# A decoder layer: moved slots for q, k and the first norm, gate magnitudes in PSUM, a down projection begun by halves of rows

## The chip, the core and the metric

One core of a Trainium2 chip. A core has five engines with a queue each: PE (TensorE, matrix products into PSUM; weight loads are shown as PEld), DVE (VectorE), ACT (ScalarE), POOL (GpSimd) and SP (SyncE, which here only issues DMAs). Engines wait for each other through semaphores. Each queue runs in order, so whatever stands behind a waiting instruction waits with it. The metric is device microseconds of one execution. The profile is one execution with its trace.

## What is computed

A post-norm decoder layer on x of 4 batches x 512 rows x 128 columns, in three sublayers, each added to its input and normalised:

```python
x = layernorm(x + attn(x))     # causal attention, 8 heads of 16, one k and v for all heads, then @ Wp + bp
x = layernorm(x + xattn(x, ctx))  # delays from a spectrum: rfft(q), rfft(k), irfft, top 12 delays, weighted shifts of v, @ Wo + bo
x = layernorm(x + ffn(x))
# ffn, quantised throughout; act_qdq divides by max|x| / 32767 over the whole tensor, rounds and multiplies back:
x = act_qdq(x)
up = act_qdq(x @ dequant(w_up).T)
gate = act_qdq(x @ dequant(w_gate).T)
sig = round(sigmoid(gate) * 65536) clipped to 0..65535, / 65536
gate = act_qdq(gate * sig)
o = act_qdq(gate * up)
return o @ dequant(w_down).T   # 128 -> 384 -> 128 columns
```

Each act_qdq needs a maximum over the whole tensor, hence a point at which all batches wait for one number.

## The kernel before, in words

Everything is one program of straight queues, one per engine, written out at build time.

**Attention loop.** Per batch 24 units (3 kinds of key tile x 8 heads), 96 in all. For each unit PE computes scores (line 1161), three units ahead; ACT takes the exponential (line 561); for each four units POOL zeroes what lies above the diagonal (`select`, line 509), and PE multiplies by v (`value_step`, line 1187), two units behind. So that the exponentials stay small, a row maximum is subtracted: PE computes score rows a second time (`max_unit`, line 1205), DVE masks and maximises them (line 784), splits the maximum into three bf16 parts, PE turns them (`max_rows`), ACT copies them to a row and SP sends that row into the stack of q parts. These maxima run some 23 units ahead of their scores.

**Slots.** Everything else of a batch is spread over its 24 units by the tables PE_SLOTS, ACT_SLOTS, DVE_SLOTS and POOL_SLOTS (lines 60 to 105): slot u lists jobs that an engine does at unit u, with the batch counted from the current one (2: two batches ahead; -1: the batch just finished). q and k of batch b + 2 are made in batch b. q is split into three bf16 parts: ACT writes the first (line 583), DVE the rest (824), ACT the second part (647), POOL the third (`q_third`, 469). SP writes the parts to DRAM and reads them back in another layout (`bounce`, line 387): part 2 cannot come back before POOL has made it, and the maxima of batch b + 2 need all of them (line 1216). SP also carries the row maxima: `bounce(2, 2)` and `bounce(3, 4)` send maxima 2 and 4 between the first two parts out and the first part's way back.

The finished batch's first norm: DVE adds and takes statistics (slot 11, line 845), POOL makes 1/std (`inv_std`, slot 11, line 476), DVE normalises (slot 17, line 811, four passes of 128 columns), POOL folds the halves (slot 18) for the spectrum, which PE multiplies in slots 20 to 22 (line 1237).

**Feed-forward, lines 1436 to 1458 on PE.** 12 gate and 12 up matmuls (4 batches x 3 column blocks, 128x512 each) into six PSUM banks in turn; ACT copies each to SBUF (line 722) and takes the signs of gate; DVE takes maxima (1080). A maximum over partitions is turned by PE (`turn_max`, 1421), the gate's after the fourth up matmul. Then for each batch: DVE rounds gate to int16 (1096; ACT for the last batch, 739), ACT takes the sigmoid (744) and the magnitude (745, int16 in place), DVE rounds the sigmoid to uint16 (1106) and multiplies both (`product`, 1083), and POOL multiplies `up` by gate's signs (549). After the next maximum ACT rounds magnitudes of up (752), the product is rounded (DVE batches 0 and 1, ACT 2 and 3), DVE multiplies again (`product` with up16). After the last maximum the result is rounded and signed (`signed`, 1129) and PE multiplies by w_down (1456), a batch at a time; `third_norm` (1138) adds and takes statistics, POOL makes 1/std and a shift, ACT normalises, SP stores a batch at a time; for the last batch ACT and DVE normalise two tiles of 128 rows each.

A `warm_up` is matmuls on a constant tile whose result nobody reads.

## Time and profile before

| | us |
|---|---|
| runs of the kernel before | 252.82 and 258.93, median 255.88 |
| the profiled execution, own time | 254.94 |
| its span, first to last instruction | 253.2 |
| busy: PE 190.3, DVE 191.1, ACT 144.3, POOL 81.9 | of 253.2 |
| mean granted clock of PE | 0.869 |

Busy time is summed over stages with different limits, so it is read stage by stage. The granted clock is 1.0 at 2.4 GHz and 0.5 at 1.2 GHz. Matmul times overlap, a busy PE may still run at half its clock, and idle time of an engine counts only where another waits for it.

### The profile page before, as it was taken

Reading aid. Unit: us, or ns where it says so; the run is one execution under the profiler, and the core shown is the slowest. Engines: PE = TensorE matmul, PEld = TensorE weight load, DVE = VectorE, ACT = ScalarE, POOL = GpSimd, SP = SyncE. Lnnn points to the kernel's source line nnn. Section 1 sums busy time; section 2 is a strip of 40 time slices with the busy share of each in tenths; the row PEclk is TensorE's granted clock in tenths of the full one; section 3 lists DMA queues with packets and bytes.
Section 4 is the critical chain, followed back from the end, with each engine's and each line's share of the span. In section 5 each row is a group of like instructions: output and inputs, shape, how many; then the busy total and the mean of one; then the engine's idle time right before and its main releaser. Section 6 shows DMA issues by size and latency. Waiting matters only on the chain.

```text
span 253.2 us, 3618 instructions
## 1 busy us (share of the span) xinstructions
PE 190.3 (75%) x1099; PEld 101.4 (40%) x1103; DVE 191.1 (75%) x598; ACT 144.3 (57%) x246; POOL 81.9 (32%) x112
## 2 busy tenths in 40 slices
PE   7786799777997799799969998797997401106970
PEld 2342125424553364445625644563443100002970
DVE  5597975994679686887481289968678999898991
ACT  2643636754657176647754210065989992996244
POOL 5002112060133812372167040171002699100183
PEclk9997558997999799999997999889999955555996
DMA  3907401172002610000000000200000000000014
GB/s 77 280 23 146 145 4 41 43 150 94 2 8 80 136 52 5 1 7 2 3 0 0 0 0 7 83 19 0 3 0 1 0 0 0 0 0 0 4 41 124
DMA packets 7364, 10.01 MB, mean 40 GB/s; under 512 B 1017, under 2 KB 5197, under 8 KB 7057
## 3 DMA queue, kind: packets, MB, share of 16 engines
q1 hardware_dynamic: 7089, 9.70, 14.5%
q8 instruction: 9, 0.15, 0.2%
q10 hardware_dynamic: 256, 0.08, 0.2%
q14 instruction: 10, 0.08, 0.1%
HBM read 7.45 MB, written 2.24 MB: 38 GB/s over the span
## 4 chain that ended last, share of the span: by engine, by line
PE 48%; DVE 27%; issue 11%; POOL 5%; DMA 4%; ACT 3%; ACTq 0%; POOLq 0%; DVEq 0%
PE ps L1202 7%; PE ps L1224 6%; PE ps L1444 6%; PE ps L1456 4%; DVE masked L784 4%; DVE early_q L1085 3%; PE ps L1180 3%; PE ps L1237 3%; DVE amax L1080 2%; PE ps L1248 2%; DVE early_x L1106 2%; DVE stats L801 2%; POOL rstd L484 2%; PE ps L1159 2%; DMA qkv<-in_qkv_dram 1%
## 5 line engine op out<-in xcount | busy, mean ns | idle before, releaser
L784 DVE CUSTOM_DVE_ANT_0 masked<-ps,maskf 128x128 bf16<-128x128 f32 (+3 forms) x128 | 57.2, 487 | 20.8 <-PE ps L1224 20.3
L566 ACT ACTIVATE early_p<-ps 128x384 f32<-128x384 f32 (+1 forms) x96 | 47.7, 527 | 33.1 <-PE ps L1180 18.7
L1224 PE MATMUL ps<-kstack,early_q 96*128 96x128 bf16 (+3 forms) x128 | 35.6, 338 | 11.7 <-DVE mpos L784 8.6
L518 POOL TENSOR_SCALAR_AFFINE_SELECT early_p<-early_p 128x512 f32<-128x512 f32 (+1 forms) x24 | 19.0, 793 | 63.0 <-ACT early_p L566 63.0
L1425 PE MATMUL ps<-ident,amax 128*128 128x128 f32 x10 | 3.3, 421 | 29.0 <-DVE amax L1045 29.0
L1202 PE MATMUL ps<-early_p,vaug 128*32 128x512 f32 (+3 forms) x256 | 23.6, 464 | 1.4 <-POOL early_p L518 1.4
L1224 PEld LDWEIGHTS ps<-kstack,early_q 96*128 96x128 bf16 x128 | 11.8, 106 | 31.0 <-DVE mpos L784 21.7
L1180 PE MATMUL ps<-early_q,kstack 99*128 99x512 bf16 (+1 forms) x64 | 23.6, 385 | 0.5 <-ACT early_q L658 0.4
L1444 PE MATMUL ps<-early_z,wT 128*128 128x512 f32 x48 | 21.3, 596 | 2.4 <-ACT early_p L722 1.5
L479 POOL TENSOR_SCALAR veps<-mv 128x4 f32<-128x4 f32 x12 | 4.6, 381 | 56.4 <-DVE mv L804 56.2
L1159 PE MATMUL ps<-warm 128*128 128x512 bf16 x52 | 17.0, 467 | 1.8 <-DVE warm L870 1.5
L549 POOL TENSOR_TENSOR early_p<-early_p,x1b 128x512 f32<-128x512 f32 x6 | 9.7, 1645 | 24.9 <-DVE amax L1080 24.9
L1425 PEld LDWEIGHTS ps<-ident,amax 128*128 128x128 f32 x10 | 2.2, 261 | 31.2 <-DVE amax L1045 30.7
L1444 PEld LDWEIGHTS ps<-early_z,wT 128*128 128x128 f32 x48 | 8.9, 190 | 13.7 <-issue 11.4
L1456 PEld LDWEIGHTS ps<-wT,early_p 128*128 128x128 f32 x96 | 10.8, 192 | 0.6 <-DVE early_p L1136 0.6
L1456 PE MATMUL ps<-wT,early_p 128*128 128x128 f32 x96 | 10.9, 275 | 0.0
L1180 PEld LDWEIGHTS ps<-early_q,kstack 99*128 99x128 bf16 x64 | 6.5, 103 | 10.7 <-ACT early_p L566 5.0
L707 ACT ACTIVATE early_z<-early_x,shiftn,rstd 128x128 f32<-128x128 f32 x14 | 5.8, 482 | 8.6 <-POOL shiftn L491 8.6
L784 DVE DVE_READ_ACCUMULATOR2_ANT mpos<- 128x1 f32 x128 | 10.6, 83 | 0.0
L1085 DVE CUSTOM_DVE_ANT_0 early_q<-early_x 128x1536 f32<-128x1536 int16 x4 | 10.4, 2612 | 0.1
L1237 PE MATMUL ps<-early_x,fold 128*128 128x256 f32 x32 | 9.8, 421 | 0.5 <-DVE fold L982 0.5
L1183 PE MATMUL ps<-early_q,kstack 99*128 99x256 bf16 x32 | 9.7, 306 | 0.5 <-ACT early_p L566 0.5
(190 smaller groups left out, 421.5 us busy)
## 6 DMA issues: line engine op xcount, KB each, us to landing
early_q<-q_parts SPq DMA_DIRECT2D x18, 128.0 KB, 3.8
q_parts<-q SPq DMA_DIRECT2D x9, 128.0 KB, 1.7
early_xT<-in_xT_dram SPq DMA_DIRECT2D x4, 256.0 KB, 3.6
out_dram<-early_z SPq DMA_DIRECT2D x4, 256.0 KB, 2.3
wraw<-in_ffn_dram SPq DMA_DIRECT2D x1, 576.0 KB, 3.9
early_x<-in_dft_dram SPq DMA_DIRECT2D x2, 256.0 KB, 5.3
early_x<-in_idft_dram SPq DMA_DIRECT2D x1, 512.0 KB, 4.0
shift<-wrapped_weights SPq DMA_DIRECT2D x1, 480.0 KB, 3.8
```

Source lines behind the costliest of these rows:

```text
L518: g.affine_select(out=v, in_=v, compare_op=ALU.is_ge, fill=0.0, base=0, pattern=pattern, channel_multiplier=-1).then_inc(probs_ready, 1)
L549: g.tensor_tensor(up[:, b, c], up[:, b, c], signs[b][:, c], ALU.mult).then_inc(up_signed, 1)
L566: s.activation(probs[:, n % RING, 0:w], ps[:, n % AHEAD, 0:w], ACT.Exp, scale=SCALE).then_inc(exp_done, 1)
L784: ins = v.tensor_tensor_reduce(masked[m % 2][:, j * w:(j + 1) * w], ps[:, 3 + m % 2, j * w:(j + 1) * w], maskf[:, T - w:T], 1.0, LOWEST, A ...
L1085: link(v.tensor_tensor_reduce(gate[:, b], a16[:, b], b16[:, b], 1.0, 0.0, ALU.mult, ALU.max, accum_out=amax[:, row, b:b + 1]))
L1159: mm(ps[:, bank, :], warm[:, 0:P], warm[:, :], start=True, stop=True)
L1180: last = mm(sc[:, 0:T - P * kind], k[0:NM, P * kind:P * (kind + 1)], q[0:NM, h, P * kind:T], start=True, stop=True)
L1202: last = mm(heads[32 * hh:32 * hh + 32, P * j:T], va[:, j, :], pt, start=(j == 0), stop=(j == 3))
L1224: last = mm(o, qstack[b % 3][0:NS, h0 + h, P * t:P * (t + 1)], kstack[b % 3][0:NS, 0:w], start=True, stop=True)
L1237: last = mm(bank(job)[:, f], fold[:, odd, half, :], dft[:, half, f], start=(half == 0), stop=(half == NHALF - 1))
L1444: mm(ps[:, k % 6, :], wT[:, k // (B * NI), kk % NI, :], xq[:, kk // NI, :], start=True, stop=True)\
L1456: last = mm(ps[:, b, P * t:P * (t + 1)], up[:, b, i * T + P * t:i * T + P * (t + 1)], wT[:, 2, i, :], start=(i == 0), stop=(i == NI - 1))
```

## The change

q's job moves from slot 12 to 8 on PE, from 13 to 9 on ACT and DVE; its second part from 15 to 10, its third part from 16 to 11, there in front of inv_std; k's jobs move by one or two slots. On SP, row maxima 2 and 4 are sent after the bounce and no longer inside it. The first norm of batches 0 to 2 is done by ACT, two passes in slot 16 and two in slot 17, with a shift that POOL makes as it does for the other norms (two more instructions). Five warm-ups stand in front of the first row maxima.

In the feed-forward the matmuls of gate and up use four banks in turn; the other three hold the gate magnitudes of one batch, which ACT writes as float32 and the first product reads from there; ACT waits for the product before. The turn of the gate maximum stands one matmul earlier. ACT rounds batch 1 of the product too; its signs of the second product come after its roundings. Batch 0 is rounded and signed in two halves of its rows and PE starts on the first; the warm-ups stand in two groups around the last turn. The last batch is summed, normalised (by DVE alone, without a shift) and stored in two halves, and its second half has a bank of its own.

```diff
@@ -63,8 +63,8 @@
...
-    12: [("q", 2)],
-    13: [("k", 2)],
+    8: [("q", 2)],
+    12: [("k", 2)],
...
@@ -78,27 +78,28 @@
...
+    9: [("q", 2)],
+    10: [("q_second", 2)],
     12: [("v", 1)],
-    13: [("q", 2)],
-    14: [("k", 2)],
-    15: [("q_second", 2)],
-    16: [("k_second", 2)],
+    13: [("k", 2)],
+    14: [("k_second", 2)],
+    16: [("normalise", -1, 0)],
+    17: [("normalise", -1, 1)],
...
     11: [("attn_proj", -1)],
-    13: [("q", 2)],
-    14: [("k", 2)],
-    17: [("normalise", -1), ("k_last", 2)],
+    9: [("q", 2)],
+    13: [("k", 2)],
+    15: [("k_last", 2)],
...
 POOL_SLOTS = {
-    11: [("inv_std", -1)],
-    16: [("q_third", 2)],
+    11: [("q_third", 2), ("inv_std", -1)],
...
+        HRING = 4
+        gabs = ps[:, HRING:HRING + NI, :].rearrange("p i t -> p (i t)")
...
+        def down(b, first, end):
+
+            bank = B if b == B - 1 and first >= NHALF else b
+            return ps[:, bank, P * first:P * end]
...
-            def bounce(b, between=None):
+            def bounce(b):
 
                 part_out(b, 0)
                 part_out(b, 1)
-                if between is not None:
-                    max_rows(between)
                 part_back(b, 0)
                 part_out(b, 2)
                 part_back(b, 1)
...
-            bounce(2, 2)
+            bounce(2)
+            max_rows(2)
             sp.dma_start(wraw[:, :, :, :].rearrange("p w k e -> p (w k e)"), ffn_in).then_inc(s_wf, 16)
             max_rows(3)
-            bounce(3, 4)
+            bounce(3)
+            max_rows(4)
...
-            for b in range(B):
+            for b in range(B - 1):
                 sp.wait_ge(y_made, b + 1)
-                if b == B - 1:
-                    sp.wait_ge(y_rest, 1)
                 sp.dma_start(out[b].rearrange("(n p) c -> p n c", p=P), y3[:, b]).then_inc(y_stored, 16)
-            sp.wait_ge(y_stored, 16 * B)
+            for h in range(2):
+                sp.wait_ge(y_rest, h + 1)
+                sp.dma_start(out[B - 1, T // 2 * h:T // 2 * (h + 1)].rearrange("(n p) c -> p n c", p=P),
+                             y3[:, B - 1, NHALF * h:NHALF * (h + 1)]).then_inc(y_stored, 16)
+            sp.wait_ge(y_stored, 16 * (B + 1))
...
-                if n < B:
+                if n == B - 1:
                     g.tensor_tensor(rstd[:, n], veps[:, :], half[:, :], ALU.pow).then_inc(rstd_made, 1)
...
-            for n in range(2 * B, 3 * B):
+            for n in range(2 * B, 3 * B - 1):
                 inv_std(n)
+            n = 3 * B - 1
+            for h in range(2):
+                c = slice(NHALF * h, NHALF * (h + 1))
+                pool.wait_ge(var_made, n + 1 + h)
+                link(g.tensor_scalar(veps[:, c], mv[:, n, c, 1], EPS, None, ALU.add))
+                g.tensor_tensor(rstd[:, n, c], veps[:, c], half[:, c], ALU.pow).then_inc(rstd_made, 1)
...
+            def first_norm(b, part):
+
+                act.wait_ge(rstd_made, b + 1)
+                for t in range(NT // 2 * part, NT // 2 * (part + 1)):
+                    ins = s.activation(x1[:, b, t, :], z1[:, t, :], ACT.Identity, bias=shiftn[:, b, t:t + 1], scale=rstd[:, b, t:t + 1])
+                if part == 1:
+                    ins.then_inc(x1_made, 1)
...
-                s.activation(hid[:, kk // NI, (kk % NI) * T:(kk % NI + 1) * T], ps[:, k % 6, :], ACT.Copy).then_inc(h_out, 1)
+                s.activation(hid[:, kk // NI, (kk % NI) * T:(kk % NI + 1) * T], ps[:, k % HRING, :], ACT.Copy).then_inc(h_out, 1)
...
                 s.activation(gate[:, b], gate16[:, b], ACT.Sigmoid, scale=col(SG)).then_inc(sig_made, 1)
-                s.activation(gate16[:, b], gate16[:, b], ACT.Abs).then_inc(gabs_made, 1)
+                if b >= 1:
+                    act.wait_ge(gabs_read, b)
+                else:
+                    act.wait_ge(x2T_read, B)
+                s.activation(gabs, gate16[:, b], ACT.Abs).then_inc(gabs_made, 1)
...
-            for b in range(2):
+            act.wait_ge(scales_h, 1)
+            for b in range(1, B):
+                s.activation(gate16[:, b], gate[:, b], ACT.Copy, scale=col(FH)).then_inc(h16_made, 1)
+
+            def product_sign(b):
                 s.activation(signs[b], up[:, b], ACT.Sign).then_inc(osign_made, 1)
-            act.wait_ge(scales_h, 1)
-            for b in range(2, B):
-                s.activation(gate16[:, b], gate[:, b], ACT.Copy, scale=col(FH)).then_inc(h16_made, 1)
-            for b in range(2, B):
-                s.activation(signs[b], up[:, b], ACT.Sign).then_inc(osign_made, 1)
+
+            def rounded(dst, src):
+                s.activation(dst, src, ACT.Copy, scale=col(FO)).then_inc(o16_made, 1)
+
+            for b in range(B - 1):
+                product_sign(b)
             act.wait_ge(scales_o, 1)
-            for b in range(1, B):
-                s.activation(gate16[:, b], gate[:, b], ACT.Copy, scale=col(FO)).then_inc(o16_made, 1)
-            for b in range(B):
-                normalise(2 * B + b, [z3[:, b, t, :] for t in range(NT)], y3[:, b], y_made, range(NT if b < B - 1 else NT // 2))
+            rounded(by_half(gate16[:, 0], 1), by_half(gate[:, 0], 1))
+            rounded(gate16[:, 1], gate[:, 1])
+            rounded(gate16[:, 2], gate[:, 2])
+            product_sign(B - 1)
+            rounded(gate16[:, B - 1], gate[:, B - 1])
+            for b in range(B - 1):
+                normalise(2 * B + b, [z3[:, b, t, :] for t in range(NT)], y3[:, b], y_made)
...
-                    elif job[0] == "normalise":
-                        normalise(job[1], z1, x1[:, job[1]]).then_inc(x1_made, 1)
...
-            def product(b, a16, b16, row):
-
-                link(v.tensor_tensor_reduce(gate[:, b], a16[:, b], b16[:, b], 1.0, 0.0, ALU.mult, ALU.max,
-                                            accum_out=amax[:, row, b:b + 1]))
+            def product(b, a, b16, row, ready):
+
+                v.tensor_tensor_reduce(gate[:, b], a, b16[:, b], 1.0, 0.0, ALU.mult, ALU.max,
+                                       accum_out=amax[:, row, b:b + 1]).then_inc(ready, 1)
+                dve.wait_ge(ready, b + 1)
...
-                product(b, gate16, sig16, 2)
+                product(b, gabs, sig16, 2, gabs_read)
...
-                if b < 2:
+                if b == 0:
                     link(v.tensor_scalar(gate16[:, b], gate[:, b], col(FH), None, ALU.mult))
                 else:
-                    dve.wait_ge(h16_made, b - 1)
+                    dve.wait_ge(h16_made, b)
                 dve.wait_ge(u16_made, b + 1)
-                product(b, gate16, up16, 0)
...
+            def signed_half(h):
+
+                if h == 0:
+                    v.tensor_scalar(by_half(gate16[:, 0], 0), by_half(gate[:, 0], 0), col(FO), None, ALU.mult).then_inc(half_made, 1)
+                    dve.wait_ge(half_made, 1)
+                    dve.wait_ge(osign_made, 1)
+                else:
+                    dve.wait_ge(o16_made, 1)
+                v.tensor_tensor(by_half(up[:, 0], h), by_half(gate16[:, 0], h), by_half(signs[0], h), ALU.mult).then_inc(oq_made, 1)
...
-                if b == 0:
-                    link(v.tensor_scalar(gate16[:, b], gate[:, b], col(FO), None, ALU.mult))
-                else:
-                    dve.wait_ge(o16_made, b)
+                dve.wait_ge(o16_made, b + 1)
...
+            def third_norm(b, tiles=range(NT)):
+
+                last = tiles[-1] == NT - 1
+                dve.wait_ge(down_filled, b + 1 + (b == B - 1 and last))
+                z, y = (a[:, b, tiles[0]:tiles[-1] + 1] for a in (z3, x2))
+                link(v.scalar_tensor_tensor(z, down(b, tiles[0], tiles[-1] + 1).rearrange("p (t c) -> p t c", c=C), col(SO),
+                                            y, ALU.mult, ALU.add))
+                norm_stats(2 * B + b, [z3[:, b, t, :] for t in range(NT)], tiles)
...
+            for h in range(2):
+                signed_half(h)
+            signed(1)
+            signed(2)
+            third_norm(0)
+            signed(B - 1)
+            third_norm(1)
+            third_norm(2)
+            third_norm(B - 1, range(NHALF))
+            third_norm(B - 1, range(NHALF, NT))
+            n = 3 * B - 1
+            for h in range(2):
+                dve.wait_ge(rstd_made, n + 1 + h)
+                for t in range(NHALF * h, NHALF * (h + 1)):
+                    ins = v.tensor_scalar(y3[:, B - 1, t, :], z3[:, B - 1, t, :], mv[:, n, t, 0:1], rstd[:, n, t:t + 1],
+                                          ALU.subtract, ALU.mult)
+                ins.then_inc(y_rest, 1)
...
                 if unit in BESIDE:
+                    if BESIDE[unit][0] == "first_rows":
+                        warm_up(5, 5)
                     side(BESIDE[unit])
...
-                if k >= 6:
-                    pe.wait_ge(h_out, k - 5)
-                mm(ps[:, k % 6, :], wT[:, k // (B * NI), kk % NI, :], xq[:, kk // NI, :], start=True, stop=True)\
+                if k >= HRING:
+                    pe.wait_ge(h_out, k - HRING + 1)
+                mm(ps[:, k % HRING, :], wT[:, k // (B * NI), kk % NI, :], xq[:, kk // NI, :], start=True, stop=True)\
                     .then_inc(h_filled, 1)
-                if k == B * NI + 3:
+                if k == B * NI + 2:
                     turn_max(1)
-            for n in range(2, 5):
-                turn_max(n)
-            pe.wait_ge(h_out, 2 * B * NI)
-            warm_up(5, 10)
+            turn_max(2)
+            turn_max(3)
+            pe.wait_ge(h16_made, 1)
+            warm_up(HRING, 10)
+            turn_max(4)
+            warm_up(HRING, 6)
             for b in range(B):
-                pe.wait_ge(oq_made, b + 1)
                 for t in range(NT):
+                    if b == 0 and t % NHALF == 0:
+                        pe.wait_ge(oq_made, t // NHALF + 1)
+                    elif t == 0:
+                        pe.wait_ge(oq_made, b + 2)
                     for i in range(NI):
-                        last = mm(ps[:, b, P * t:P * (t + 1)], up[:, b, i * T + P * t:i * T + P * (t + 1)], wT[:, 2, i, :],
+                        last = mm(down(b, t, t + 1), up[:, b, i * T + P * t:i * T + P * (t + 1)], wT[:, 2, i, :],
                                   start=(i == 0), stop=(i == NI - 1))
-                last.then_inc(down_filled, 1)
+                    if t == NT - 1 or b == B - 1 and t == NHALF - 1:
+                        last.then_inc(down_filled, 1)
```

## Rows read from the trace of the kernel before

**Rows 1.** windows by stage: columns us; busy PE, PEld, DVE, ACT, POOL (instructions); clock.

```profile
24.90:141.20 116.30, 103.35 (x710) 52.61 (x711) 83.00 (x318) 67.23 (x141) 40.13 (x45) 0.90 0.16 42
...
191.70:217.80 26.10, 6.85 (x16) 2.70 (x14) 25.59 (x32) 21.20 (x21) 18.25 (x11) 0.73 0.00 0
217.80:231.50 13.70, 2.42 (x6) 1.48 (x8) 11.38 (x25) 11.73 (x9) 0.00 (x0) 0.50 0.00 0
231.50:253.20 21.70, 13.93 (x104) 11.75 (x102) 16.09 (x43) 10.33 (x17) 8.25 (x16) 0.81 0.17 49
```

**Rows 2.** windows inside the attention loop and the gap before it; same columns.

```profile
22.50:23.70 1.20, 0.00 (x0) 0.00 (x0) 1.06 (x7) 0.00 (x0) 0.00 (x0) 0.83 0.73 116
26.30:40.00 13.70, 12.32 (x46) 3.67 (x44) 11.30 (x47) 6.14 (x13) 1.28 (x2) 0.50 0.30 88
56.20:58.80 2.60, 0.02 (x1) 0.00 (x0) 1.57 (x6) 0.98 (x3) 0.66 (x1) 1.00 0.67 215
60.50:63.90 3.40, 3.40 (x17) 2.07 (x15) 1.55 (x8) 2.64 (x6) 0.15 (x1) 0.51 0.00 0
77.90:83.70 5.80, 2.78 (x22) 1.23 (x21) 5.80 (x19) 3.42 (x8) 2.88 (x3) 1.00 0.44 107
```

**Rows 3.** chain that ended last, around 51 us: start us, us, what.

```profile
51.04 1.57 POOL q L473
...
52.62 3.12 DMA q_parts<-q
...
55.76 3.02 DMA early_q<-q_parts
```

**Rows 4.** timeline of PE: start us, us, engine, line, operation, tiles, count.

```profile
39.43 0.31 PE L1184 MATMUL ps<-early_q,kstack 99*128 99x128 bf16 x1
...
43.08 1.02 PE L1248 MATMUL ps<-early_xT,qkv 128*128 128x512 f32 x2
...
53.44 0.38 PE L1180 MATMUL ps<-early_q,kstack 99*128 99x512 bf16 x1
...
156.88 2.32 PE L1159 MATMUL ps<-warm 128*128 128x512 bf16 x10
```

**Rows 5.** instructions by form: shapes xcount | busy us, mean ns | idle before.

```profile
L784 DVE CUSTOM_DVE_ANT_0 masked<-ps,maskf 128x512 bf16<-128x512 f32 x32 | 21.5, 686 | 11.6 <-PE ps L1224 11.4
...
L1085 DVE CUSTOM_DVE_ANT_0 early_q<-early_x 128x1536 f32<-128x1536 int16 x4 | 10.4, 2612 | 0.1
...
L1085 DVE CUSTOM_DVE_ANT_0 early_q<-early_x,early_w 128x1536 f32<-128x1536 int16 x4 | 7.0, 1758 | 0.1
...
L707 ACT ACTIVATE early_z<-early_x,shiftn,rstd 128x128 f32<-128x128 f32 x14 | 5.8, 482 | 8.6 <-POOL shiftn L491 8.6
...
L1106 DVE TENSOR_SCALAR early_x<-early_q 128x1536 uint16<-128x1536 f32 x4 | 4.7, 1169 | 0.0
...
L491 POOL TENSOR_SCALAR shiftn<-shiftn 128x4 f32<-128x4 f32 x8 | 1.9, 244 | 0.7
```

**Rows 6.** timeline of DVE, batch 1's norm.

```profile
80.11 2.40 DVE L811 TENSOR_SCALAR early<-z,mv,rstd 128x128 f32<-128x128 f32 x4
```

**Rows 7.** timelines of POOL and PE, batch 3; in brackets idle before, releaser.

```profile
128.58 2.13 POOL L481 TENSOR_TENSOR rstd<-veps,half 128x4 f32<-128x4 f32 x1
...
131.38 1.25 PE L1202 MATMUL ps<-early_p,vaug 128*32 128x512 f32 x8 [1.36 <-POOL early_p L518]
```

**Rows 8.** timelines of PE, DVE and POOL in the gate and up stage.

```profile
176.42 14.00 PE L1444 MATMUL ps<-early_z,wT 128*128 128x512 f32 x32 [0.92 <-ACT early_z L716]
...
190.68 0.29 DVE L1050 TENSOR_REDUCE gmax<-ps 128x1 f32<-128x128 f32 x1 [1.33 <-PE ps L1425]
...
195.82 1.61 DVE L1106 TENSOR_SCALAR early_x<-early_q 128x1536 uint16<-128x1536 f32 x1
...
195.46 2.98 POOL L549 TENSOR_TENSOR early_p<-early_p,x1b 128x512 f32<-128x512 f32 x2 [4.80 <-DVE amax L1080]
```

**Rows 9.** timeline of DVE, its last instructions.

```profile
249.62 0.60 DVE L811 TENSOR_SCALAR early_z<-early_x,mv,rstd 128x128 f32<-128x128 f32 x2 [2.08 <-POOL shiftn L491]
```

More of the change, by code:

```diff
@@ L682, in _ @@
                             second_part((job[0][0], job[1]))
+                        elif job[0] == "normalise":
+                            first_norm(*job[1:])
                         else:
@@ L796, in max_unit, with norm_stats @@
                         .then_inc(mparts_made, 1)
-            def norm_stats(n, z):
-                for t in range(NT):
+            def norm_stats(n, z, tiles=range(NT)):
+                for t in tiles:
                     ins = v.bn_stats(stats[:, n % 2, t, :], z[t])
                 link(ins)
-                for t in range(NT):
+                for t in tiles:
                     ins = v.bn_aggr(mv[:, n, t, :], stats[:, n % 2, t, :])
```

16 lines of the change are left out of this document (4 added, 12 removed).

## The prediction

> **What bounds the kernel now.** I read the stage table first, then the list of waits, the chain that ended last, and the timelines around its longest waits. The stage table [rows 1] gives three facts. In the attention loop (24.9 to 141.2 us) PE is busy 103.4 of 116.3 us, DVE 83.0, ACT 67.2, POOL 40.1: PE sets the pace there, and what can be won is its gaps and its slow clock (mean granted clock 0.90). In the gate and up stage (191.7 to 217.8) DVE is busy 25.6 of 26.1 us. In the second product (to 231.5) DVE is busy 11.4 of 13.7 and ACT 11.7, and in the down stage DVE has 16.1 of 21.7. So: PE in the loop, DVE behind it. The windows of the loop [rows 2] show where it loses: a gap of 1.2 us with no matmul at 22.5; a granted clock of 0.50 (1.2 GHz) from 26.3 to 40; a stall of 2.6 us at 56.2; 3.0 us of PE idle between 77.9 and 83.7 while DVE is busy for all 5.8; and behind each of the last two gaps 3.4 us at half clock in which PE is busy throughout (the one at 60.5 is shown, the other starts at 84.4).
>
> **Part by part.** The sum is made against the profiled execution: span 253.2 us, own time 254.94, 1.7 us around it. It is 0.9 us under the median of the two runs, 255.88; they lie 6.1 us apart.
>
> (a) *Bounce of batch 2.* The chain at 51 us [rows 3]: q_third on POOL 1.57, its part to DRAM 3.12, back 3.02, landed at 58.8, where PE's 2.6 us stall ends. The job "q" sits at slot 12 of PE, at 43.08; slot 8 follows the score matmul at 39.43 [rows 4], so q starts some 3.6 us earlier. q_third moves five slots, from 16 to 11; score 24, thirteen slots after that at 39.43, ran at 53.44 [rows 4], so a slot is some 1.08 us and q_third would start 5.4 earlier, at 45.6, and land at 53.3, three us before it is wanted. The stall goes. The moved jobs issue the same DMAs, but on SP's queue the next row maxima now stand behind them (rival 3). The slow stretch behind the stall costs 1.7 (3.4 us at half clock). But DVE was busy 1.57 of those 2.6 us [rows 2], so only 1.0 of the stall is surely free, the rest as DVE gets earlier too: its q pass, priced by the mask of the same size at 0.69 [rows 5], goes into time in which PE is the later one. I take 3.5; bounds 1.0 and 2.6 + 1.7 + 0.7 = 5.0.
>
> (b) *The norm off DVE.* In batch 1 its four passes take 2.40 us at 80.11 [rows 6], beside 2.9 us of POOL work in the 5.8 us in which DVE is full and PE idles 3.0 [rows 2]. Norm and q pass take 3.1 us off DVE there, so the gaps could go and with them the slow stretch, 1.7: 4.7 at most. On ACT the norm is four passes of 0.48 [rows 5], two in slot 16 and two in 17, each pair in front of an exp. ACT has the room (67 of 116 us), but scores wait for exps three units back, so part is given back. I take 3.5, bounds 1.0 and 4.7. In batch 2 PE is almost gapless around the norm: 0.3, bounds 0 and 1.1.
>
> (c) *POOL's longer inv_std.* Two more instructions, each like the one of 0.24 [rows 5], with their hand-overs taken as 0.6. For batches 0 and 1 the select behind it is wanted some us later: nothing. For batch 2 it is on the path: rstd ends at 130.71 (2.13 long) and PE's wait of 1.36 before 131.38 is for the select behind it [rows 7]. ACT's norm waits for the same rstd with an exp queued behind it, which PE needs only after the delayed value step. Cost 0.8, bounds 0 and 2.0.
>
> (d) *Five warm-ups in the gap at 22.5.* DVE is busy 11.3 of the 13.7 us between 26.3 and 40 [rows 2], so a faster PE there frees at most DVE's waits, 2.4 us. The gap is 1.2 us, with the clock rising in it (0.83); ten warm-ups at full clock take 2.32 us [rows 4], so five take 1.2, and twice that, 2.3, at half clock: they push the first rows back by up to 1.1. Whether they hold the clock afterwards no row shows: 0.7, bounds -1.1 and 2.4.
>
> Loop: 3.5 + 3.5 + 0.3 - 0.8 + 0.7 = 7.2 us.
>
> (e) *First product.* 2.61 us each, four of them, while the second product, same form, takes 1.76 [rows 5]. What differs: POOL multiplies signs beside the first and is silent beside the second. The timeline shows the hold-up [rows 8]: the rounding of the sigmoids, 1.17 on average, takes 1.61 at 195.82 beside POOL's pair. The Trainium skill, "SBUF — State Buffer", section "Who interferes with whom", says that a DVE instruction with two SBUF inputs takes turns with a GpSimd one that reads SBUF, and one with a single SBUF input does not; by that the product from PSUM drops to the undisturbed price. Against the change speaks the Trainium skill's "VectorE: DVE Perf Modes", section "The TRN2 errata — SBUF-src ops pay a fixed extra latency per instruction": a fixed part of 120 cycles from PSUM against 58 from SBUF, an estimate of 0.06 us more per product, 0.26 in all, which no row here shows. By rows: the nearest with one input in PSUM and one in SBUF is the mask, 0.686 for 512 columns; three of them are 2.06, the clean product is 1.76; so 1.76 to 2.06, or 2.61 if the cause is another. I take 1.76, the row of the same width: 4 x 0.85 = 3.4 us on the engine that bounds the stage.
> The turn of the gate maximum comes one matmul earlier: DVE waited 1.33 us for it [rows 8], behind matmuls of 0.87 (14.0 us for 32 records, two to a matmul): 0.85 more. Given back: POOL is no longer held up by the product, so the rounding meets it more often, 1.61 for 1.17: three times 0.4, 1.2. ACT's new wait for the product before (one PSUM buffer) stands in front of its Abs, with three evictions queued behind it; DVE, which needs those, stays the later engine, so nothing, and if the product stayed at 2.61 ACT would only follow it. Four eviction banks for six: PE is ahead of ACT; nothing. Gain 3.0, bounds 0.5 and 4.2.
>
> (f) *Second product and down stage.* One rounding, like the 1.17 row, moves from DVE to ACT, which is the busier of the two [rows 1]: +0.4, bounds -0.5 and 1.0. PE starts the down projection half a rounding and half a signing earlier, yet DVE works 16.1 us there either way: 0, bounds -0.5 and 0.5.
>
> (g) *The end.* DVE's last norm waited 2.08 us for POOL [rows 9]. Without the shift (0.6), and with two DVE tiles instead of ACT's two behind the last rstd (2 x 0.48 for 0.60), 0.9 goes; halving costs more instructions on DVE (0.4) and one more rstd in POOL's queue (0.3 of it exposed). +0.2, bounds -0.7 and 1.0.
>
> Feed-forward: 3.0 + 0.4 + 0 + 0.2 = 3.6. Sum 7.2 + 3.6 = 10.8: 254.94 - 10.8 = **244.1 us**. All low bounds together lose 2.3 (257.2); all high ones gain 19.9 (235.0).
>
> **Rivals.**
> 1. *The loop's stalls are replaced.* ACT carries the norm in front of its exps and PE waits there, or the slow stretches come back after other gaps. For it: two exps per batch stand behind 0.96 us of norm. Against it: ACT is idle 42% of the loop. Then (a) and (b) keep their low bounds, 2.0, and (c), (d) cancel: 254.94 - 2.0 - 3.6 = 249.3. Chance 0.19.
> 2. *The product does not get faster*, since the 2.61 is the unsigned operand's or the pair's own. For it: all four cost nearly the same though POOL's part varies. Against it: the hold-up in [rows 8]. (e) is then 0.5: 254.94 - 7.2 - 1.1 = 246.6. Chance 0.10.
> 3. *Slower: the row maxima behind the bounce on SP.* max_rows of the next batch's first half now leaves only when the last q part is in DRAM. The scores that need it run at 53.44; with a landing as long as q's 3.02 it must leave by 50.4, and by (a) it does so at 50.3: no room. If q_third came as late as today, it would leave at 55.8: 5.3 us of stall, 2.7 more than today's, and in batch 1, where no such stall stands now, 5.3 and 1.7 of slow clock, with (a) and (b) lost: 254.94 + 2.7 + 5.3 + 1.7 - 3.6 = 261.0. Against it: each us that q_third ends after 47.3 costs only one, and today's 8.0 us from q to q_third hold a wait for the select of slot 16 that is gone. It decides from some 3 us. Chance 0.05.
> 4. *Gains and losses cancel* within 2%: low bounds of (a), (b) and (e), 254.94 - 2.0 - 1.1 = 251.8. Chance 0.07.
>
> **How the numbers follow.** The forecast has 0.59; its own range is 240 (high bounds of (a), (b), (e)) to 248 (some two fifths of them missing). To hold 8 in 10 the range takes in rival 2 and most of rival 1: 238 to 250. Faster by over 2% (under 249.8; 2% is about what a measurement of this kernel can tell from no change) are the forecast, rival 2 and two thirds of rival 1: 0.82. Within 2%: the rest of rival 1 and rival 4: 0.13. Slower: 0.05.
>
> **What the profile after would show.** Right: no wait of PE for q_parts; granted clock near 1.0 where the two slow stretches of 3.4 us were; no norm of DVE in the loop, and PE idle for less than 1 us ahead of batch 0's freq matmuls; first products at 1.8 us beside POOL; a gate and up stage of some 23 us for 26. Wrong: PE waiting for exps around slots 16 to 20 (rival 1), products at 2.6 (rival 2), PE waiting for the copy from mrow (rival 3), or new stretches at clock 0.5. The forecast falls if the stalls of (a) and (b) hid DVE work that then lies open, or if a slow stretch comes at another place of the loop.

## The result, and the profile after

The kernel after took 242.83 us (median of 11 runs, 241.3 to 245.27), the kernel before 254.75 beside it (10 runs, 251.53 to 258.93): 11.9 us less by the medians. The ratio is 0.9563 with a 95% interval of 0.9519 to 0.9606; it compares undisturbed runs alone, and by it the gain is some 11 us. Forecast were 244.1 us and 238 to 250. The profiled execution of after took 241.30 us (span 239.5), 13.6 less than that of before, so the two profiles overstate the change by some 2 us; where, the table shows. Its columns are the time between the same instructions in both traces (first score, first weighted shift of the spectral part, first gate matmul, the turns of the four later maxima, the end).

| stretch | before | after | less | forecast |
|---|---|---|---|---|
| start to first score | 24.91 | 22.99 | 1.9 | 0 |
| first score to first shift (the loop) | 135.99 | 129.19 | 6.8 | 7.2 (a to d) |
| first shift to first gate matmul | 15.52 | 15.46 | 0.1 | 0 |
| to the turn of gate's maximum | 13.84 | 12.98 | 0.9 | |
| to the turn of the product's maximum | 27.80 | 25.25 | 2.6 | 3.0 with the row above (e) |
| to the last turn | 11.60 | 11.17 | 0.4 | 0.4 (f) |
| to the end | 23.54 | 22.46 | 1.1 | 0.2 (f, g) |

The 1.9 us at the start belong to no edit: PE's queue is the same up to the first warm-up, at 20.41. The first two matmuls on x took 1.10 us there and 1.70 in before, and before had a slow stretch (one at half clock, 0.5) at 19.5 that after lacks.

The windows by stage of after, in the columns of [rows 1], with the slow stretch of the loop as last line:

```profile
22.98:132.45 109.47, 99.89 (x710) 51.70 (x711) 77.84 (x306) 71.30 (x153) 40.55 (x51) 0.92 0.19 47
...
182.05:205.60 23.55, 9.50 (x18) 3.44 (x16) 23.10 (x32) 21.22 (x22) 15.27 (x11) 0.78 0.00 1
205.60:218.60 13.00, 6.40 (x19) 2.65 (x20) 10.37 (x24) 12.75 (x9) 0.00 (x0) 0.61 0.00 0
218.60:239.50 20.90, 11.21 (x98) 10.79 (x96) 16.69 (x47) 11.65 (x17) 8.39 (x16) 0.92 0.18 51
...
24.70:38.30 13.60, 12.04 (x44) 3.97 (x44) 11.01 (x47) 6.16 (x12) 1.28 (x2) 0.50 0.30 88
```

Beside [rows 1] the loop has become 6.8 us shorter while PE does the same 710 matmuls (99.9 us busy for 103.4, clock 0.92 for 0.90). DVE lost 5.2 us of work there, ACT took 4.1 on. The gate and up stage went from 26.10 to 23.55 with DVE still busy for nearly all of it (23.10). At 24.7 the long slow stretch of [rows 2] is there again, 13.6 us for 13.7, in spite of the warm-ups.

Timeline of PE after, at the places of [rows 2] and [rows 7]; in brackets the idle time before and what ended it:

```profile
54.85 0.38 PE L1286 MATMUL ps<-kstack,early_q 96*128 96x128 bf16 x4
...
72.73 0.39 PE L1286 MATMUL ps<-kstack,early_q 96*128 96x256 bf16 x2 [1.05 <-DVE mpos L827]
...
74.78 0.34 PE L1286 MATMUL ps<-kstack,early_q 96*128 96x384 bf16 x1 [0.41 <-DVE mpos L827]
...
122.74 1.07 PE L1264 MATMUL ps<-early_p,vaug 128*32 128x512 f32 x8 [1.96 <-POOL early_p L533]
```

The same places in before:

```profile
58.83 0.40 PE L1224 MATMUL ps<-kstack,early_q 96*128 96x128 bf16 x4 [2.60 <-DMA early_q<-q_parts]
...
79.08 0.34 PE L1224 MATMUL ps<-kstack,early_q 96*128 96x384 bf16 x1 [1.12 <-DVE mpos L784]
...
83.70 0.34 PE L1224 MATMUL ps<-kstack,early_q 96*128 96x384 bf16 x1 [1.91 <-DVE mpos L784]
```

The maxima of batch 2 begin at 54.85 without a wait, where PE stood 2.60 us. The waits at the place of batch 1's norm are 1.05 and 0.41 for 1.12 and 1.91. The wait for the select in batch 3 rose from 1.36 to 1.96.

Instructions by form after, beside [rows 5]:

```profile
L1126 DVE CUSTOM_DVE_ANT_0 early_q<-ps,early_x 128x1536 f32<-128x1536 f32 x4 | 7.0, 1758 | 0.1
...
L1126 DVE CUSTOM_DVE_ANT_0 early_q<-early_x,early_w 128x1536 f32<-128x1536 int16 x4 | 7.0, 1759 | 0.8 <-DVE amax L1126 0.7
...
L1148 DVE TENSOR_SCALAR early_x<-early_q 128x1536 uint16<-128x1536 f32 x4 | 5.5, 1387 | 0.0
...
L564 POOL TENSOR_TENSOR early_p<-early_p,x1b 128x512 f32<-128x512 f32 x6 | 8.2, 1394 | 23.5 <-DVE amax L1121 23.5
```

The first product takes 1.758 us for 2.612, as forecast the price of the second. The rounding of the sigmoids pays part of it back, 1.387 for 1.169, and POOL's multiplication gained: it had been 1.645 in before (the form of L549).

### The profile page after: what moved, and what is told of

It reads as the page before. It is cut to its first block, busy times and chain, and to the rows that moved or that the text cites. A ratio compares the mean times of both kernels' runs of the same rounds, so it can differ in the third digit from the quotient of the medians.

```text
span 239.5 us, 3644 instructions
## 1 busy us (share of the span) xinstructions
PE 187.7 (78%) x1109; PEld 99.4 (41%) x1114; DVE 182.8 (76%) x589; ACT 149.8 (63%) x258; POOL 79.4 (33%) x118
## 3 DMA queue, kind: packets, MB, share of 16 engines
q1 hardware_dynamic: 7105, 9.70, 15.6%
## 4 chain that ended last, share of the span: by engine, by line
PE 43%; DVE 32%; issue 11%; POOL 6%; ACT 4%; DMA 2%; POOLq 0%; DVEq 0%
PE ps L1264 8%; PE ps L1286 6%; DVE masked L827 6%; PE ps L1508 5%; PE ps L1242 3%; POOL rstd L499 3%; PE ps L1299 3%; DVE amax L1121 3%; DVE stats L844 3%; ACT early_w L787 2%; DVE early_x L1148 2%; DVE early_p L1185 2%; DVE early_q L1126 2%; PE ps L1245 2%; PE ps L1310 2%
## 5 line engine op out<-in xcount | busy, mean ns | idle before, releaser
L827 DVE CUSTOM_DVE_ANT_0 masked<-ps,maskf 128x128 bf16<-128x128 f32 (+3 forms) x128 | 57.1, 487 | 16.1 <-PE ps L1286 15.6
L1286 PE MATMUL ps<-kstack,early_q 96*128 96x128 bf16 (+3 forms) x128 | 34.0, 322 | 7.3 <-DVE mpos L827 6.6
L1508 PE MATMUL ps<-early_z,wT 128*128 128x512 f32 x48 | 23.1, 637 | 4.0 <-ACT early_p L753 3.1
L1221 PE MATMUL ps<-warm 128*128 128x512 bf16 x62 | 18.7, 440 | 6.8 <-ACT early_x L790 5.1
L1242 PE MATMUL ps<-early_q,kstack 99*128 99x512 bf16 (+1 forms) x64 | 22.7, 371 | 0.7 <-ACT early_q L687 0.4
L1286 PEld LDWEIGHTS ps<-kstack,early_q 96*128 96x128 bf16 x128 | 11.1, 103 | 24.2 <-DVE mpos L827 18.3
L1508 PEld LDWEIGHTS ps<-early_z,wT 128*128 128x128 f32 x48 | 9.2, 199 | 16.8 <-issue 8.2
L564 POOL TENSOR_TENSOR early_p<-early_p,x1b 128x512 f32<-128x512 f32 x6 | 8.2, 1394 | 23.5 <-DVE amax L1121 23.5
L1221 PEld LDWEIGHTS ps<-warm 128*128 128x128 bf16 x67 | 7.0, 108 | 14.4 <-ACT early_x L790 5.0
L499 POOL TENSOR_TENSOR rstd<-veps,half 128x4 f32<-128x4 f32 x10 | 11.4, 1144 | 0.8
L1525 PEld LDWEIGHTS ps<-wT,early_p 128*128 128x128 f32 x96 | 10.8, 192 | 2.1 <-DVE early_p L1179 2.1
L738 ACT ACTIVATE early_xT<-ps,shiftn,rstd 128x128 f32<-128x128 f32 x13 | 5.0, 456 | 8.2 <-POOL shiftn L506 8.2
L1121 DVE TENSOR_REDUCE amax<-early_q 128x1 f32<-128x512 f32 x12 | 7.4, 678 | 3.4 <-ACT early_q L753 3.4
```

Source lines behind the costliest of these rows:

```text
L499: ins = g.tensor_tensor(rstd[:, n], veps[:, :], half[:, :], ALU.pow)
L827: ins = v.tensor_tensor_reduce(masked[m % 2][:, j * w:(j + 1) * w], ps[:, 3 + m % 2, j * w:(j + 1) * w], maskf[:, T - w:T], 1.0, LOWEST, A ...
L1121: return v.tensor_reduce(amax[:, row, kk:kk + 1], hid[:, kk // NI, (kk % NI) * T:(kk % NI + 1) * T], AX.X, ALU.max, apply_absolute_value=True)
L1221: mm(ps[:, bank, :], warm[:, 0:P], warm[:, :], start=True, stop=True)
L1242: last = mm(sc[:, 0:T - P * kind], k[0:NM, P * kind:P * (kind + 1)], q[0:NM, h, P * kind:T], start=True, stop=True)
L1286: last = mm(o, qstack[b % 3][0:NS, h0 + h, P * t:P * (t + 1)], kstack[b % 3][0:NS, 0:w], start=True, stop=True)
```

## Experiments

Each is compared with the kernel before on the same chip; times in us are medians, ratios are against before.

**The four parts alone.** *loop_only* is before with the change's tables, order on SP, norm on ACT and warm-ups; *ffn_only* is before with everything from the gate matmuls on. *slots_only* and *norm_only* divide the loop:

```diff
# slots_only: PE, ACT, DVE, POOL slots of q and k and the order on SP, but
+DVE_SLOTS  17: [("normalise", -1)]      # the norm stays on DVE
# norm_only: the norm on ACT (and POOL's shift for it), but q and k as before
+ACT_SLOTS  16: [("k_second", 2), ("normalise", -1, 0)], 17: [("normalise", -1, 1)]
```

> The kernel before with the change's attention loop alone: slots of q and k, order on SP, first norm on ACT, the five warm-ups; feed-forward as before. Theory (the prediction's terms a to d): 7.2 us less than before, some 247.6 for a median of 254.75 before; no wait of PE for q_parts, no half clock at 60 and 84 us, PE's wait for the select of batch 3 about 2 us. By the two traces side by side it is 6.9 (8.8 at the first gate matmul, of which 1.9 stood already at the first score and came from the loading of the inputs and a slow stretch at 19.5 us, not from an edit): 247.9. Rival: much of the loop's gain is that one execution's clock, and the loop alone gives 4 or less: 250.8 or more.

> The kernel before with the change's feed-forward alone. Theory (terms e to g): 3.6 us less, 251.2 for 254.75. By the two traces side by side, in which the stretch from the first gate matmul to the end went from 76.8 to 71.9 us: 4.9 less, 249.9, with first products of 1.76 and the down projection beginning 1.5 us sooner against the last turn. Rival: the feed-forward follows what the loop leaves behind (clock, order), and alone gives 2 or less: 252.8 or more.

> The kernel before with the moved slots of q and k and the new order on SP alone; the norm stays on DVE in slot 17 and the rest is as before. Theory (term a): 3.5 us less, 251.3 for 254.75 (bounds 1.0 and 5.0): the 2.6 us wait for q_parts and the slow stretch behind it are gone, those of 78 to 88 us stay. Rival (the stall hid DVE work): DVE's norm and masks lie open in its place and 1.0 or less is left: 253.8 or more.

> The kernel before with the first norm of batches 0 to 2 on ACT alone, with POOL's longer inv_std; q and k stay in their slots. Theory (terms b and c): 3.8 - 0.8 = 3.0 us less, 251.8 for 254.75: DVE's idle-free stretch at 78 to 84 us is shorter, PE's gaps there and the slow stretch at 84 go, PE's wait for the select of batch 3 grows from 1.36 by 0.6 to 2.0. Rival: the gaps at 78 to 84 us were made by q's pass and the masks, and the norm's 2.4 us give 1 or less: 253.8 or more.

Beside 253.12 us for before: loop_only 249.0, ratio 0.985 (0.981 to 0.989); ffn_only 248.6, 0.985 (0.978 to 0.991); slots_only 248.0, 0.985 (0.979 to 0.991); norm_only 252.8, 0.999 (0.994 to 1.004). So the slots alone give what the whole loop gives, and the norm on ACT gives nothing that can be measured. The forecast had booked 3.5 us for each. By the medians loop_only gained 4.1 us, near its rival's 4 and far from the 7 of its theory; norm_only gained 0.3 for 3.0; ffn_only gained 4.5, between the 3.6 and the 4.9 named; slots_only gained 5.1 by the medians and 3.8 by the ratio for 3.5, but its theory had let the gaps at 78 to 84 us stand. Timelines of PE, then DVE and POOL, of slots_only:

```profile
54.78 0.38 PE L1224 MATMUL ps<-kstack,early_q 96*128 96x128 bf16 x4
...
72.67 0.39 PE L1224 MATMUL ps<-kstack,early_q 96*128 96x256 bf16 x2 [1.05 <-DVE mpos L784]
...
74.71 0.34 PE L1224 MATMUL ps<-kstack,early_q 96*128 96x384 bf16 x1 [0.40 <-DVE mpos L784]
...
75.06 1.11 DVE L811 TENSOR_SCALAR early<-z,mv,rstd 128x128 f32<-128x128 f32 x4
...
66.38 1.16 POOL L473 TENSOR_TENSOR q<-qrest,q 128x512 bf16<-128x512 f32 x1 [1.27 <-ACT q L647]
```

With the norm still on DVE, not only the stall of batch 2 is gone: the waits around batch 1's norm are 1.05 and 0.40, those of after. And the norm's four passes take 1.11 us at 75.06, where [rows 6] have 2.40. Why they took 2.40 stands in the trace of before, which I had not looked at beside that row (DVE in batch 2, then POOL in batch 1):

```profile
108.41 1.11 DVE L811 TENSOR_SCALAR early<-z,mv,rstd 128x128 f32<-128x128 f32 x4
...
80.15 0.64 POOL L518 TENSOR_SCALAR_AFFINE_SELECT early_p<-early_p 128x512 f32<-128x512 f32 x1 [3.66 <-ACT early_p L566]
80.76 1.16 POOL L473 TENSOR_TENSOR q<-qrest,q 128x512 bf16<-128x512 f32 x1
```

The same four passes took 1.11 one batch later, and 1.77 in batch 3 (at 130.75), beside selects of POOL from 130.69 to 131.93. In batch 1 POOL's select and its q_third ran from 80.15 to 81.92 beside the norm (80.11 to 82.51). The moved q_third lies at 66.38 and leaves the norm alone. The Trainium skill's "SBUF — State Buffer", section "Who interferes with whom", counts `tensor_scalar` in its fast two-port modes among the DVE instructions that take turns with GpSimd, though it has one input; the 2.40 beside 1.11 agree. My words for that section in the prediction had left the two-port modes out, and I had not read the norm by it.

And the norm alone: PE of norm_only.

```profile
59.02 0.40 PE L1233 MATMUL ps<-kstack,early_q 96*128 96x128 bf16 x4 [2.55 <-DMA early_q<-q_parts]
...
77.84 0.34 PE L1233 MATMUL ps<-kstack,early_q 96*128 96x384 bf16 x1 [1.12 <-DVE mpos L795]
...
82.27 0.67 PE L1246 MATMUL ps<-early_x,fold 128*128 128x256 f32 x2 [1.12 <-POOL fold L500]
...
128.16 1.06 PE L1211 MATMUL ps<-early_p,vaug 128*32 128x512 f32 x8 [1.96 <-POOL early_p L519]
```

The stall of batch 2 stands (2.55), the gaps of batch 1 are 1.12 and 1.12, the second now for POOL's fold, which stands behind q_third in its queue; and the select of batch 3 costs 0.6 more. 0.8 won, 0.6 lost.

In the rows the parts add up. The loop, first score to first shift, took 133.56 us in ffn_only (whose loop is that of before, with slow stretches at 103 and 151 us in place of those at 60, 84 and 132), 132.49 in norm_only, 129.68 in slots_only, 128.94 in loop_only. The feed-forward, first gate matmul to end, took 76.7 to 76.8 in the three with the old one, 72.9 in ffn_only (with a slow stretch of 6.8 us over the start of its down projection) and 71.9 in after.

**What the first product waits for.** *pool_idle*: before, with POOL all but idle beside the products. *sig_int16*: before, with two operands of one type. *sbuf_product*: after, with the product read from SBUF again.

```diff
# pool_idle
-                c = slice(i * T, (i + 1) * T)
+                c = slice(i * T, i * T + 1)
# sig_int16: sig16 is I16
-    link(v.tensor_scalar(sig16[:, b], gate[:, b], 65536.0, 65535.0, ALU.mult, ALU.min))
+    link(v.tensor_scalar(sig16[:, b], gate[:, b], 32767.0, 32767.0, ALU.mult, ALU.min))
# sbuf_product
-    s.activation(gabs, gate16[:, b], ACT.Abs).then_inc(gabs_made, 1)
+    s.activation(gate16[:, b], gate16[:, b], ACT.Abs).then_inc(gabs_made, 1)
-    product(b, gabs, sig16, 2, gabs_read)
+    product(b, gate16[:, b], sig16, 2, gabs_read)
```

> The kernel before, but POOL multiplies one column of each 512 by gate's signs where it multiplied all (the other signs are left out of the computation), so that POOL is all but idle beside the first products. Theory (a shared access of POOL and DVE holds the product up): products of 1.76 us where they were 2.61, and roundings of the sigmoids of 1.0 where one took 1.61. Rival (the price belongs to the pair of int16 and uint16 operands): products stay at 2.6.

> The kernel before, but the sigmoid is rounded to 32767ths as int16 instead of 65536ths as uint16 (its values change with it); POOL multiplies all signs as before. Theory (a shared access of POOL and DVE): products stay at 2.6 us. Rival (the pair of int16 and uint16): products of 1.76, as the second products with two int16 operands have.

> The kernel after, but the magnitudes of gate are again written to SBUF as int16 in place and the first product reads them there; banks, order and the rest as after. Theory (term e): the four products go back from 1.76 to 2.6 us, 3.4 us on DVE, and as POOL is then held up by them and meets the roundings less, 1.2 comes back: 2.2 to 3.4 slower than after, 245.0 to 246.2 for 242.8. Rival (banks or the earlier turn made the gain): products return to 2.6 but the time stays within 1 us of after's.

Instructions by form of pool_idle, of sig_int16 and of sbuf_product:

```profile
L1086 DVE CUSTOM_DVE_ANT_0 early_q<-early_x 128x1536 f32<-128x1536 int16 x4 | 7.0, 1758 | 0.1
...
L1107 DVE TENSOR_SCALAR early_x<-early_q 128x1536 uint16<-128x1536 f32 x4 | 3.8, 949 | 0.0
```

```profile
L1085 DVE CUSTOM_DVE_ANT_0 early_q<-early_x 128x1536 f32<-128x1536 int16 x4 | 10.5, 2613 | 0.1
...
L1106 DVE TENSOR_SCALAR early_x<-early_q 128x1536 int16<-128x1536 f32 x4 | 4.7, 1168 | 0.0
```

```profile
L1122 DVE CUSTOM_DVE_ANT_0 early_q<-early_x 128x1536 f32<-128x1536 int16 x4 | 10.5, 2615 | 0.1
...
L1144 DVE TENSOR_SCALAR early_x<-early_q 128x1536 uint16<-128x1536 f32 x4 | 4.7, 1170 | 0.0
```

With POOL idle the unchanged product takes 1.758 us, with int16 on both sides and POOL at work 2.613. So POOL beside it is the cause and the operands' type is none. The roundings go the same way, 0.949 with POOL idle and 1.17 beside it. In sbuf_product the products are at 2.615 and the roundings at 1.170 again; the stretch between the turns of gate's and the product's maximum is back at 27.80 us. It took 245.64 us, ratio 0.974 (0.964 to 0.983): 2.8 more than after in its own comparison, and as much more than no_warm (242.89) on the same chip, inside the 2.2 to 3.4 expected. By the rows it is less: the feed-forward, first gate matmul to end, took 73.81 us for 71.86, 1.95 more, because the way from the product's turn to the last turn fell from 11.17 to 10.54. In after DVE waits 0.67 us on that way, at 211.43, for ACT's rounding of batch 1, which ends at 211.30; in sbuf_product it does not wait. So the sooner product gives 0.6 us back there. The two that compute something else took 248.2 and 256.6 us in one run each; from these nothing is read.

The Trainium skill's "VectorE: DVE Perf Modes", section "The TRN2 errata — SBUF-src ops pay a fixed extra latency per instruction", had the product from PSUM 0.06 us dearer, by the prediction's estimate from its figures. The trace does not agree: 1.758 from PSUM in after, 1.758 from SBUF in pool_idle.

**The warm-ups.** *no_warm* is after without them:

```diff
-                    if BESIDE[unit][0] == "first_rows":
-                        warm_up(5, 5)
```

> The kernel after without the five warm-ups in front of the first row maxima. Theory (term d): 0.7 us slower than after (bounds 0.9 faster and 2.4 slower), 243.5 for 242.8, the slow stretch of 13.6 us that begins at 25 coming sooner or lasting longer. Rival, by the trace of after (that stretch is as long there as before): no difference of more than 0.3 us, and the first score begins within 0.2 us of after's.

It took 242.89 us; after took 242.83 and 242.68 in its own comparisons. The ratio is 0.966 (0.961 to 0.971), where after has 0.956 and 0.957, but before took 251.76 us beside no_warm and 254.75 and 254.29 beside after: by the ratios alone the warm-ups could be worth some 2 us. The rows do not show it: the loop took 128.77 us without them, 129.19 and 129.45 with them. Window of the slow stretch in no_warm, columns as in [rows 1]:

```profile
19.40:39.90 20.50, 17.98 (x75) 6.21 (x75) 16.39 (x70) 8.86 (x17) 2.60 (x4) 0.50 0.42 104
```

The half clock lasts 20.5 us here and 13.6 in after. What the warm-ups do to it is not shown by this pair: slots_only, which lacks them too, has it for 13.5 us (24.6 to 38.1). The way from the first score to the first context matmul, through that stretch, is 32.9 us without them and 33.1 with them; DVE is busy for 16.4 of the 20.5 us here and for 11.0 of the 13.6 there. The rival was right on the time; the first score, at 24.93, says nothing, since the kernels with warm-ups have it between 22.99 and 25.07.

**The norm and POOL in the new loop.** *after_again* is after unchanged, *norm_dve* is after with the first norm back on DVE in slot 17, *std_late* an attempt to beat after: POOL's 1/std goes behind the select that it held up.

```diff
# std_late
-    11: [("q_third", 2), ("inv_std", -1)],
+    11: [("q_third", 2)],
+    12: [("inv_std", -1)],
-    16: [("normalise", -1, 0)],
-    17: [("normalise", -1, 1)],
+    17: [("normalise", -1, 0)],
+    18: [("normalise", -1, 1)],
```

> The kernel after, unchanged, as the base of the three beside it and beside the kernel before on one chip. Theory (the parts add up: 3.8 us by the slots, 3.9 by the feed-forward, the norm nothing): 8 to 9 us less than before, a ratio of 0.965 or so. Rival (the parts need each other): 11 us less, 0.956, as in its first measurement.

> The kernel after with the first norm of batches 0 to 2 back on DVE in slot 17 and POOL's shorter 1/std. Theory of the prediction (terms b and c: 3.5 + 0.3 - 0.8): 3.0 us slower than after. Rival, from the runs of the parts (the moved slots alone closed the gaps that I gave to the norm): within 1 us of after, PE's waits at the place of batch 1's norm 1.05 and 0.40 us as in after, and PE's wait for the select of batch 3 back at 1.36.

> The kernel after with POOL's 1/std one slot later (12, behind that slot's select) and ACT's two pairs of norm passes in slots 17 and 18. Theory (term c: in batch 3 the select waits behind POOL's 1/std, and PE 1.96 us for the select): that wait falls to some 0.5 us, and the time by 1.4 us against after; batches 0 and 1 unchanged within 0.4. Rival: the norm, now later, holds exps and the fold up as long as the select was held up, and the time stays within 0.5 us of after's or is longer.

Beside 254.29 for before: after_again 242.7, ratio 0.957 (0.951 to 0.962); norm_dve 244.2, 0.961 (0.956 to 0.966); std_late 244.7, 0.964 (0.960 to 0.969). PE and DVE of norm_dve:

```profile
125.75 1.07 PE L1255 MATMUL ps<-early_p,vaug 128*32 128x512 f32 x8 [1.36 <-POOL early_p L532]
...
76.65 1.11 DVE L843 TENSOR_SCALAR early<-z,mv,rstd 128x128 f32<-128x128 f32 x4
```

The loop takes 129.45 us in norm_dve and 129.45 in after_again: the select's wait is back at 1.36, and the norm costs DVE the 1.11 us of its undisturbed price. Of the 3.0 us forecast for (b) and (c) the two ratios leave some 1.0 us, inside their intervals, and the rows of the loop nothing. after_again has the number of its rival, to which the end of the next section comes back. std_late's rows (PE, ACT, POOL):

```profile
126.16 0.28 PE L1246 MATMUL ps<-early_q,kstack 99*128 99x256 bf16 x1 [1.50 <-ACT early_p L588]
...
127.68 0.55 PE L1374 MATMUL ps<-ident,early_w 128*128 128x128 f32 x3 [1.18 <-ACT wT L645]
...
124.86 0.88 ACT L667 ACTIVATE early<-z,shiftn,rstd 128x128 f32<-128x128 f32 x2 [2.03 <-POOL shiftn L507]
...
124.78 0.64 POOL L534 TENSOR_SCALAR_AFFINE_SELECT early_p<-early_p 128x512 f32<-128x512 f32 x1
```

The select of slot 12 is no longer held up, but 1/std ends 0.6 us later, measured from the select before it (8.3 us for 7.7), and ACT stands 2.03 us at the norm, where it stood 1.79 in after, with exps and a copy of weights queued behind it. PE, which the select no longer stops, runs into these: it waits 1.50 us for an exp and 1.18 for the copy, 2.7 us for the 1.96 removed. Its loop took 130.19 us, 0.7 more than in after_again, and the way from there to the first gate matmul, which no edit touches, 17.0 us for 15.5. My theory for it fell; the expected rival held.

**The row maxima behind the bounce.** *late_third* is after with q and k in their slots of before:

```diff
-    8: [("q", 2)],
-    12: [("k", 2)],
+    12: [("q", 2)],
+    13: [("k", 2)],
# ACT: q 13, k 14, q_second 15, k_second and norm 16; DVE: q 13, k 14, k_last 17
-    11: [("q_third", 2), ("inv_std", -1)],
+    11: [("inv_std", -1)],
+    16: [("q_third", 2)],
```

> The kernel after with q and k in the slots that they had before (12 and 13 on PE, the third part of q in slot 16 on POOL), but with the order on SP of after, in which row maxima 2 and 4 go behind the bounce. Theory (rival 3 of the prediction): PE waits some 5 us for the row of maxima in batch 0 and in batch 1, each beyond today's waits there, and the time is 16 us above after's, some 259 for 242.8. Rival (the order on SP costs nothing, the row has room): only the stall for q_parts of batch 2 and the gaps of batch 1 come back, 4 to 5 us, some 247.

One run, 259.44 us: 16.8 above after_again on the same chip. PE and SP of late_third, then SP and PE of after:

```profile
58.40 0.58 PE L1242 MATMUL ps<-early_q,kstack 99*128 99x512 bf16 x1 [5.13 <-DMA early_q<-mrow]
...
91.69 0.59 PE L1242 MATMUL ps<-early_q,kstack 99*128 99x512 bf16 x1 [4.17 <-DMA early_q<-mrow]
...
52.67 2.20 SPq L397 DMA_DIRECT2D early_q<-q_parts  x3
54.91 0.76 SPq L413 DMA_DIRECT2D early_q<-mrow  x1
```

```profile
43.35 4.01 SPq L397 DMA_DIRECT2D early_q<-q_parts  x3
47.86 0.76 SPq L413 DMA_DIRECT2D early_q<-mrow  x1
...
52.00 0.38 PE L1242 MATMUL ps<-early_q,kstack 99*128 99x512 bf16 x1
```

The row of maxima leaves at 54.91, behind the last way back of q, and PE waits 5.13 us for it in batch 0 and 4.17 in batch 1. In after it leaves at 47.86. The scores that need it run at 52.00 there, so the change has some 1 us of room after a landing as long as in [rows 3], an estimate: the new order on SP needs the moved slots. The moved slots under the old order were not run.

## Why the prediction was right, and where its steps were not

The time (244.1 for 242.8), the direction and the range held. The sum of the terms is 10.8, the gain some 11 to 12. That they come so close is in part luck: alone, the loop gained 4.1 us by the medians for the 7.2 forecast and the feed-forward 4.5 for 3.6, and the rest of the gain is the open point at the end of this section. Of the signs named for the profile after, one failed: PE idles 1.05 and 0.41 us ahead of batch 0's freq matmuls, where less than 1 us was named. The terms:

- **(a), 3.5 forecast.** Right in its mechanism: the third part of q comes at 41.17 in after (forecast 45.6; 2.5 us of the difference remain when both are counted from the first score) and PE does not wait. Alone it gave 3.8 us by the ratio. But this holds what I had booked at (b): by PE's waits 2.6 of the stall and 1.6 of batch 1's gaps.
- **(b), 3.5.** The step that failed. Two things went wrong: I read the price of the norm from the one batch in which POOL's select and q_third doubled it [rows 6], while 108.41 in the same trace has 1.11; and I let the gap go to the norm instead of asking what else lay in it. The norm on ACT is worth nothing alone and some 1 us at most in the new loop. The total of (a) and (b) came near the profile only because the 1.7 us of each slow stretch were counted too, and the profiled execution of before happened to have both: the executions of ffn_only and pool_idle have the same loop without these stretches and 2.4 us less (133.56 and 133.54 for 135.99). sig_int16, the same loop once more, has both and took 136.35. So such a stretch followed the stall in two executions of four, and the forecast took it as certain (rows below).
- **(c), 0.8.** PE's wait grew by 0.60 (1.36 to 1.96).
- **(d), 0.7.** Nothing in the medians and in the rows; the ratios leave some 2 us open. The bound named its reason, that DVE is busy there, and the middle value ignored it.
- **(e), 3.0.** Measured 0.86 at the turn and 2.55 between the two turns, 3.4 in all: four products by 0.85 give 3.4, the turn 0.86 (forecast 0.85), the roundings take 0.87 (forecast 1.2). Of this 0.6 is given back on the way to the last turn (sbuf_product), a term that the forecast did not have; 2.8 are left. The cause is shown by pool_idle and sig_int16, and rival 2 is out.
- **(f) and (g), 0.6.** The way to the last turn gained 0.43 (forecast 0.4); that these agree is luck, since it would be 1.06 without the 0.6 that (e) costs there. DVE's work from the last scale to its last statistics took 15.9 us for 16.0, as forecast. What lies behind these statistics became 0.6 us shorter (5.0 for 5.7), forecast were 0.2. Not foreseen were 0.3 at the last turn, which the warm-ups ahead of it bring into full clock: its two matmuls take 0.49 us at 217.04 in after and 0.80 at 229.66 in before. No run takes (f) and (g) apart.
- **Rival 3** (slower) did not come, but late_third shows that its price was about right: 5.13 and 4.17 for the 5.3 named, 259.4 us for 261.0. By the rows two small margins kept it away: counted from the first score, the row leaves 0.5 us sooner than forecast (q_third's 2.5 us are mostly lost in SP's queue, whose three ways back take 4.01), and the scores that need it run 0.5 us later than in before.

For (b), windows of ffn_only (the first two) and of sig_int16, columns as in [rows 1]; beside [rows 2] the stretch at 60 is there or not in the same loop:

```profile
60.30:63.70 3.40, 3.40 (x28) 2.10 (x27) 2.38 (x10) 1.79 (x5) 0.63 (x1) 1.00 0.01 4
103.20:106.60 3.40, 3.40 (x18) 1.14 (x17) 2.98 (x14) 0.65 (x2) 2.04 (x4) 0.53 0.01 4
...
60.30:63.70 3.40, 3.40 (x16) 1.86 (x15) 1.39 (x7) 2.67 (x6) 0.00 (x0) 0.50 0.04 16
```

Timelines of POOL (the first line) and DVE of after for (a) and the last points, beside [rows 8] and [rows 9]:

```profile
41.17 1.16 POOL L488 TENSOR_TENSOR q<-qrest,q 128x512 bf16<-128x512 f32 x1 [1.65 <-ACT q L676]
...
181.04 0.29 DVE L1091 TENSOR_REDUCE gmax<-ps 128x1 f32<-128x128 f32 x1 [0.48 <-PE ps L1489]
...
235.36 0.60 DVE L1210 TENSOR_SCALAR early_z<-early_x,mv,rstd 128x128 f32<-128x128 f32 x2 [0.89 <-POOL rstd L572]
236.38 0.60 DVE L1210 TENSOR_SCALAR early_z<-early_x,mv,rstd 128x128 f32<-128x128 f32 x2 [0.41 <-POOL rstd L572]
```

The wait before the gate maximum is 0.48 for 1.33, and the 2.08 us before the last norm are 0.89 and 0.41.

One thing stays open. The ratios of loop and feed-forward alone multiply to 0.970, with some 0.01 to either side; together they have 0.956 and 0.957. A part of this can be the base: before took 253.12 us beside the parts and 254.75 and 254.29 beside the whole. The rows of the stages add up (4.6 us and 4.9), and some 1.5 us of the rest lie between first shift and first gate matmul: there after, after_again, no_warm and sbuf_product took 15.5 to 15.6 us, and loop_only, slots_only, norm_only and norm_dve 16.9 to 17.0, these with a slow stretch in or just ahead of that part. It is not the two parts together that keep these 1.5 us away: before has neither and took 15.5 (with a slow stretch there as well, from 163 to 166), std_late has both and took 17.0. What decides it no run tells.

## What to carry to other kernels

Before the price of an instruction is taken from a trace, look at the same form elsewhere in it: one that costs twice as much in one place tells of its neighbour, and moving the neighbour is the cheaper cure. DVE work beside POOL was such a case twice here (2.40 and 1.11 for the norm, 2.61 and 1.76 for the product). When a gap has two candidates, each taken alone tells whose it was; a sum that comes out right does not.
